# A decoder layer over 16 tiles on one core: rounds replaced by one written-out order, PSUM banks tile by tile

## The chip, the cores and the metric

The kernel runs on one core of a Trainium2 chip. The metric is the device time of one execution in microseconds. Its engines are named as in the profile: PE (TensorE; its weight loads are shown apart as PEld), DVE (VectorE), ACT (ScalarE), POOL (GpSimd) and SP (SyncE, which here only issues transfers).

## The reference, cut to what matters

```python
x = x + attn(layernorm(x), Wq, Wk, Wv, Wo)            # 16 heads of 16, causal, softmax
x = x + xattn(layernorm(x), ctx_2048, mask, ...)      # cross attention; its output is scaled by
                                                      # residual_scale, normalised, times gamma, plus beta
x = x + ffn(layernorm(x), w_gate_up, w_down)          # bitlinear twice: weights rounded to -1, 0, 1 times a
                                                      # scale, activations to 8 bits by their row's maximum;
                                                      # between them silu(a) * b
```

x and ctx_2048 are 32 x 64 x 256 in float32, the hidden width of the feed-forward part is 1024. The rows of all batches are 2048, so there are 16 tiles of 128 rows (two batches of 64 each). The quantised weights need the mean of the absolute values of the whole weight, which is computed on the chip.

## The kernel before, in words

Each tile n passes three stages. Stage A is self attention: statistics and normalisation of the input (`statsA`, `mvA`, `vepsA`, `rstdA`, `xnA`), its transpose, the projections q1, k1 and v1, a causal mask and the scores in four banks of PSUM, their maximum (`negmax`), subtraction (`scA`, in two halves), exponential (`probA`), transposes of the probabilities (`probT`), the mixing of the values (`mix_A`), the division `onA`, a transpose and the output projection, whose sum with the input is `x1`. Stage B is cross attention of the same form, without the maximum: `xnB`, q2, k2, v2, scores, `expB`, a clip on POOL (`probB`), `mix_B`, `onB`, the output projection and then `yD`, `uD`, `x2`. Stage C is the feed-forward part: `xcC`, `amax`, `xrC` (rounded), its transpose, `gate_up` in two halves, tanh, four DVE products into `hh`, two maxima (`hmax`), a chain of one-column instructions (`hsc`), `hr` on ACT, the transpose of it, `hT` on ACT, the down projection and `fin`, which SP stores.

The work is written as rounds. Each engine has a function `body(i)` that `rounds` calls for i from 0 to 40. In it every operation stands at one place, for the tile `n = i - lag` with the operation's own fixed lag: stage A's products run at lag 15, stage B's mostly at 16, stage C's gate and up products at 17 and its down product at 18. So every round in the middle has on each engine the same instructions in the same order, with three or four tiles in flight. The engines run their own queues strictly in the written order and meet at semaphores, one per operation (`need(engine, name, n)` waits until operation `name` of tile n is done). PSUM has 8 banks, and each operation has one bank for all tiles (`V_1`, `PT_0`, `UP_0A` and so on).

What is done once lies between the rounds' first pieces: the constants on POOL, `parameters` on DVE (it needs the small inputs), the sums of absolute weights (`weight_sum`, three instructions on DVE that write `wabs`), the scales (`weight_scales`), and the rounding and quantisation of gate-up and down weights (DVE and ACT; on DVE `quantise` writes `wgu_q` and `wdn_q`). `hold_clock` issues 24 products of constants at the start of PE, which nothing reads. All inputs except two small ones are issued on SP's queue: the tiles 0 and 1 of x, the attention weights, the 2 MB of gate-up and 1 MB of down weights, and behind them the tiles 2 and 3 of x.

Of the kernel before, what the change touches and what calls it, by code (L numbers as in the profile page):

```python
# [14 lines left out]
P = 128  # L15
# [24 lines left out]


XT_A, QK_1, V_1, PT_0, PT_1, PV_A, OT_A, Y_A = 7, 5, 6, 6, 5, 6, 5, 6
XT_B, Q_2, K_2, V_2, PV_B, OT_B, Y_B, XQT = 7, 7, 5, 4, 1, 1, 2, 4
H_T, DOWN, W_SUM, BV_T, BV_Y = 4, 6, 4, 0, 1
SC_A = (0, 1, 2, 3)
SC_B = (4, 5, 6, 7)
UP_0A, UP_0B = 0, 1
UP_1A, UP_1B = 2, 3


def decoder_layer(nc, xs, ctxT, mask, wq1, wk1, wv1, wo1, wq2, wk2, wv2, wo2, vectors, wgu, wdn,
                  out):
    ctx = ExitStack()
    with ctx:
# [29 lines left out]
        xin, ctx_sb = ring("xin", [P, C], copies=4), ring("ctx_sb", [P, CC, P])  # L84
        xnA, xnB = ring("xnA", [P, C]), ring("xnB", [P, C])
        x1, x1b, x2 = ring("x1", [P, C], copies=3), ring("x1b", [P, C]), ring("x2", [P, C], copies=3)
# [19 lines left out]
        th, hh, hr = ring("th", [P, F], copies=1), ring("hh", [P, F]), ring("hr", [P, F], copies=1)  # L106
# [23 lines left out]
        def score_rows(banks):  # L130
# [9 lines left out]
        s_par = sem("parameters_ready")  # L140
# [6 lines left out]
        s_bvt, s_bvc, s_bvw, s_bors = sem("value_bias_turned"), sem("value_bias_copied"), sem("value_bias_projected"), sem("output_bias_ready")  # L147
        names = """
            statsA mvA vepsA rstdA xnA_ready xn_t_A xnT_A_ready k1_done qT_ready v1_done v1_11_ready
            scores1_done negmax_ready sub0_done sub1_done expA0_done expA1_done p_t_0 p_t_1 pT1_ready  # L150
            pvA_done rsumA_ready onA_ready o_t_A oTA_ready yA_done x1_ready statsB mvB vepsB rstdB xnB_ready
            xn_t_B xnT_B_ready q2_done k2_done kT1_ready v2_done stB_done expB_done clip_done pvB_done
            rsumB_ready onB_ready o_t_B oTB_ready yB_done yD_ready statsD mvD vepsD rstdD uD_ready x2_ready
            statsC mvC vepsC rstdC xcC_ready amax_ready xclip_ready xrecip_ready xmul_ready sx2_ready
# [826 lines left out]
```

## Time and profile before

| | us |
|---|---|
| median of 3 runs | 326.51 (326.02 to 327.28) |
| the profiled execution, its own time | 326.56 |
| its span, first to last instruction | 324.8 |
| PE busy, DVE busy, ACT busy | 281.0, 258.1, 213.2 |

The span is what the trace covers, and 1.76 us of the execution's time lie around it. Busy time is the union of an engine's instructions. A product on PE is shown from its start to its modelled end, which overlaps the next one, so the distance from one start to the next start is what it costs.

### The profile page before, as it was taken

The numbers are of one execution on the slowest core, as the hardware profiler recorded it, in microseconds if no ns is written. First come the engines' busy times: TensorE is split into PE (matmuls) and PEld (weight loads), VectorE is DVE, ScalarE is ACT, GpSimd is POOL, SyncE is SP. The second block draws the span as 40 slices with busy tenths as digits, with TensorE's granted clock in tenths as the row PEclk, the third lists the DMA queues.
The fourth block names the chain that finished last, engine by engine and source line by source line (L and its number), as shares of the span: only waits on it lengthen the run. The fifth ranks groups of instructions, "written<-read, shape, count | busy, mean of one in ns | idle before, by whom it ended". The sixth has DMA issues, their size and how long they took to land.

```text
span 324.8 us, 8782 instructions
## 1 busy us (share of the span) xinstructions
PE 281.0 (87%) x3570; PEld 224.7 (69%) x3586; DVE 258.1 (79%) x696; ACT 213.2 (66%) x469; POOL 93.2 (29%) x187
## 2 busy tenths in 40 slices
PE   3738989899999999999999999999999999966333
PEld 3626778687878787869696969687877878744212
DVE  3243999998989898989898989898988979767560
ACT  1232577777787869595959595968787777753212
POOL 7100054232424242424141414142322323232200
PEclk9975899999999999999999999999999999998575
DMA  8930000001010101010101010101001010000000
GB/s 273 420 118 0 16 20 19 18 18 34 16 37 16 34 18 35 16 35 18 34 18 34 19 34 7 42 6 35 18 5 33 0 35 3 18 1 18 0 16 16
DMA packets 8680, 12.63 MB, mean 39 GB/s; under 512 B 1088, under 2 KB 7232, under 8 KB 8384
## 3 DMA queue, kind: packets, MB, share of 16 engines
q1 hardware_dynamic: 8352, 11.54, 10.3%
q8 instruction: 28, 0.46, 0.6%
q10 hardware_dynamic: 288, 0.54, 0.5%
q14 instruction: 12, 0.10, 0.1%
HBM read 9.97 MB, written 2.10 MB: 37 GB/s over the span
## 4 chain that ended last, share of the span: by engine, by line
PE 46%; ACT 37%; DVE 7%; DMA 4%; issue 2%; SPq 2%; POOL 1%; POOLq 0%; ACTq 0%; DVEq 0%
PE psum L449 15%; PE psum L455 10%; PE psum L461 10%; PE psum L491 5%; ACT expB L427 5%; PE psum L483 4%; ACT hT L379 4%; DMA xin<-in_xs 4%; ACT th L419 3%; ACT kbd L362 2%; ACT qbd L389 2%; PE psum L466 2%; ACT probA L413 2%; ACT xnTB L374 2%; ACT kbd L364 2%
## 5 line engine op out<-in xcount | busy, mean ns | idle before, releaser
L260 POOL TENSOR_SCALAR probB<-expB,hi_all 128x1024 f32<-128x1024 f32 x16 | 17.9, 1121 | 106.9 <-ACT expB L427 106.9
L499 PE MATMUL psum<-wgu_q,xqT 128*128 128x512 bf16 x112 | 30.0, 387 | 3.0 <-DVE scA L869 1.0
L362 ACT ACTIVATE kbd<-psum,head 128x256 f32<-128x256 f32 x16 | 7.6, 474 | 30.7 <-PE psum L455 30.7
L330 ACT ACTIVATE oTB<-psum 128x256 f32<-128x256 f32 x16 | 6.1, 384 | 27.5 <-PE psum L461 27.5
L353 ACT ACTIVATE hr<-hh,codedc,hsc 128x1024 f32<-128x1024 f32 x16 | 19.9, 1242 | 5.5 <-DVE hsc L769 5.4
L461 PE MATMUL psum<-ident,probA 128*128 128x128 f32 x128 | 17.6, 283 | 5.8 <-ACT probA L413 5.5
L499 PEld LDWEIGHTS psum<-wgu_q,xqT 128*128 128x128 bf16 x128 | 10.5, 99 | 14.3 <-issue 3.7
L903 DVE SCALAR_TENSOR_TENSOR hh<-th,psum 128x512 f32<-128x512 f32 x16 | 11.0, 688 | 11.1 <-ACT th L419 11.1
L455 PEld LDWEIGHTS psum<-xnTA,wq 128*128 128x128 f32 x128 | 18.4, 209 | 1.8 <-issue 0.9
L461 PEld LDWEIGHTS psum<-ident,probA 128*128 128x128 f32 x128 | 15.1, 146 | 6.6 <-ACT probA L413 5.8
L455 PE MATMUL psum<-xnTB,wq 128*128 128x128 f32 x128 | 18.5, 288 | 1.3 <-ACT xnTB L374 0.8
L854 DVE TENSOR_REDUCE negmax<-psum 128x16 f32<-128x1024 f32 x16 | 19.4, 1213 | 0.0
L491 PEld LDWEIGHTS psum<-vB,probB 128*64 128x64 f32 x512 | 16.2, 138 | 4.6 <-POOL probB L260 4.6
L491 PE MATMUL psum<-vB,probB 128*64 128x34 f32 x512 | 18.0, 225 | 1.5 <-POOL probB L260 1.4
L449 PE MATMUL psum<-wdn_q,hT 128*128 128x256 bf16 x128 | 18.3, 291 | 1.1 <-ACT hT L379 1.1
L455 PE MATMUL psum<-xnTA,wq 128*128 128x128 f32 x128 | 18.7, 294 | 0.6 <-ACT xnTA L344 0.6
L483 PE MATMUL psum<-vA,probT 128*64 128x34 f32 x512 | 18.5, 229 | 0.7 <-ACT probT L321 0.7
L455 PEld LDWEIGHTS psum<-xnTB,wq 128*128 128x128 f32 x128 | 15.5, 191 | 5.1 <-ACT xnTB L374 4.5
L876 DVE SCALAR_TENSOR_TENSOR fin<-psum,hsc,x 128x256 f32<-128x256 f32 x16 | 7.7, 484 | 13.2 <-PE psum L449 13.2
L449 PE MATMUL psum<-wo,oTA 128*128 128x256 f32 x64 | 17.4, 397 | 0.6 <-ACT oTA L339 0.6
L449 PE MATMUL psum<-wo,oTB 128*128 128x256 f32 x64 | 17.5, 398 | 0.5 <-ACT oTB L330 0.5
L483 PEld LDWEIGHTS psum<-vA,probT 128*64 128x64 f32 x512 | 17.1, 143 | 1.1 <-ACT probT L321 1.1
(153 smaller groups left out, 825.9 us busy)
## 6 DMA issues: line engine op xcount, KB each, us to landing
xin<-in_xs SPq DMA_DIRECT2D x16, 128.0 KB, 2.1
ctx_sb<-in_ctxT SPq DMA_DIRECT2D x16, 128.0 KB, 2.3
wgu_f<-in_wgu SPq DMA_DIRECT2D x1, 2048.0 KB, 10.0
out<-fin SPq DMA_DIRECT2D x16, 128.0 KB, 1.7
wdn_f<-in_wdn SPq DMA_DIRECT2D x1, 1024.0 KB, 12.1
vectors_sb<-in_vectors ACTq DMA_DIRECT2D x1, 514.5 KB, 3.9
wq<-in_wq SPq DMA_DIRECT2D x2, 256.0 KB, 8.2
wk<-in_wk SPq DMA_DIRECT2D x2, 256.0 KB, 8.7
```

Source lines behind the costliest of these rows:

```text
L260: pool.tensor_scalar(probB(n)[:], expB(n)[:], hi_all[:, n:n + 1], E_LO, ALU.min, ALU.max)\
L353: act.activation(hr(n)[:], hh(n)[:], ACT.Identity, bias=codedc[:], scale=hsc(n)[:, 2:3])\
L362: act.activation(kbd(n)[:, :, :, 1, :], bank(QK_1)[:, C:2 * C].rearrange("p (c b k) -> p c b k", c=CC, b=NB), ACT.Copy, scale=head[:, 1:2])
L379: act.activation(hT(n)[:], bank_codes(H_T, F).rearrange("p (c t) -> p c t", c=FC), ACT.Copy, bias=-float(CODE))\
L427: act.activation(expB(n)[:], score_banks(SC_B), ACT.Exp, scale=SCALE)\
L449: last = pe.matmul(dst, x[:, c, :], w[:, c, :], start=(c == 0), stop=(c == n - 1))
L455: last = pe.matmul(dst[:, o * P:(o + 1) * P], w[:, c, o * P:(o + 1) * P], x[:, c, :], start=(c == 0), stop=(c == CC - 1))
L461: last = pe.transpose(dst[:, c * P:(c + 1) * P], src[:, c * P:(c + 1) * P], idt[:])
L483: last = pe.matmul(bank(k)[b * S:(b + 1) * S, n * VW:(n + 1) * VW], prob_t[:, n % PC, n // PC, b, :], v[:, b, n, :], start=True, stop=True ...
L491: last = pe.matmul(bank(k)[h * S:(h + 1) * S, n * VW:(n + 1) * VW], prob[:, n % PC, (n // PC) * P + h * S:(n // PC) * P + (h + 1) * S], v[ ...
L499: last = pe.matmul(bank(k), x[:, c, :], wgu_q[:, c, f0:f0 + HALF], start=(c == 0), stop=(c == CC - 1))
L854: dve.tensor_reduce(negmax(n)[:].rearrange("p (r m) -> p r m", r=PC), score_rows(SC_A), AX.X, ALU.max, negate=True)\
```

## The change

There are no rounds any more. On each engine every operation is a small function of a tile, `do_negmax(n)` and the like, and one written-out sequence of calls covers all 16 tiles. The lag between the three stages of a tile differs from tile to tile: stage A runs up to four or five tiles ahead of stage C. The bank of each operation comes from a table with one entry per tile, and where a bank passes from one use to another, a wait stands in PE's sequence. Several buffers that existed once exist twice (`scA`, `probA`, `expB`, `probB`, `probT`, `th`, `hr`), x has six input buffers for four and the context three for two. Each operation has a semaphore of its own. The first inputs are issued on two queues, SP's and ACT's. PE holds its clock with 64 constant products in place of 24 at the start, and with 141 more spread over the end. The products, their shapes and counts are otherwise the same, as are the instructions of DVE, ACT and POOL.

```diff
-XT_A, QK_1, V_1, PT_0, PT_1, PV_A, OT_A, Y_A = 7, 5, 6, 6, 5, 6, 5, 6
+XT_A = (2, 3, 1, 0, 7, 1, 7, 7, 6, 0, 1, 7, 0, 6, 6, 1)
+QK_1 = (2, 1, 2, 1, 6, 1, 0, 6, 4, 7, 7, 0, 7, 6, 0, 2)
...
-        xin, ctx_sb = ring("xin", [P, C], copies=4), ring("ctx_sb", [P, CC, P])
+        xin, ctx_sb = ring("xin", [P, C], copies=6), ring("ctx_sb", [P, CC, P], copies=3)
-        scA, probA = ring("scA", [P, PC, CC * P], copies=1), ring("probA", [P, PC, CC * P], copies=1)
+        scA, probA = ring("scA", [P, PC, CC * P]), ring("probA", [P, PC, CC * P])
...
         def _(sp):
-            sp.dma_start(xin(0)[:], xs[0]).then_inc(x_loaded[0], 16)
-            for n, src in (("wq1", wq1), ("wk1", wk1), ("wv1", wv1)):
-                sp.dma_start(w_sb[n][:], src).then_inc(s_w[n], 16)
...
-            for n in (2, 3):
-                sp.dma_start(xin(n)[:], xs[n]).then_inc(x_loaded[n], 16)
+            load_x(0)
+            load("wk1", w_sb["wk1"], wk1)
+            load_x(1)
+            load("wk2", w_sb["wk2"], wk2)
+            load("wo1", w_sb["wo1"], wo1)
+            load("wq2", w_sb["wq2"], wq2)
+            load_x(2)
+            load_x(3)
+            load("wgu", wgu_f, wgu)
+            load("wdn", wdn_f, wdn)
+            sp.dma_start(ctx_sb(2)[:], ctxT[2]).then_inc(ctx_loaded[2], 16)
...
+            do_ldx(4); do_ldx(5); do_ldc(3); do_ldx(6); do_ldx(7); do_ldc(4); do_ldx(8); do_ldc(5); do_ldx(9)
...
         @block.scalar
         def _(act):
+            load("wq1", wq1)
+            load("wv1", wv1)
+            act.dma_start(ctx_sb(0)[:], ctxT[0]).then_inc(ctx_loaded[0], 16)
+            load("wv2", wv2)
...
         @block.tensor
-            hold_clock(24, 3)
+            hold_clock(24, 7)
+            hold_clock(40, 7)
+            do_k2(0); do_v2(0); do_xn_t_A(0); do_xn_t_A(1); do_q1(0); pe.wait_ge(sems["xnT_A_ready"], 2); do_v1(0)
...
+            do_xq_t(14); do_up0(14); pe.wait_ge(sems["fin_ready"], 13); do_up1(14)
+            hold_clock(14, 6)
+            do_h_t(13)
...
         @block.vector
+            def do_negmax(n):
+                dve.wait_ge(sems["scores1_done"], n + 1)
+                dve.tensor_reduce(negmax(n)[:].rearrange("p (r m) -> p r m", r=PC), score_rows(SC_A[n]), AX.X, ALU.max,
+                                      negate=True)\
+                    .then_inc(sems["negmax_ready"], 1)
...
+            do_statsA(2); do_statsA(3); do_mvA(2); do_mvA(3); do_statsA(4); do_xnA(2); do_mvA(4); do_xnA(3)
+            do_negmax(0); do_statsA(5); do_sub0(0); do_sub1(0)
```

The order of instructions shows what this moves. First PE at its start, before the change (`ctx_sb` is the context's tile, `causal_q` the mask, `probA` the probabilities):

```order
L505 MATMUL psum<-identb 128x128 x24
L603 MATMUL psum<-ident,bv_sides 128x128 x2
L461 MATMUL psum<-ident,xnA 128x128 x2
L455 MATMUL psum<-xnTA,wq 128x128 x4
L466 MATMUL psum<-causal_q,identb 128x256 x4
L455 MATMUL psum<-xnTA,wk 128x128 x4
L449 MATMUL psum<-wv,xnTA 128x256 x2
L474 MATMUL psum<-kbd,qT 64x128 x16
L461 MATMUL psum<-ident,xnA 128x128 x2
L461 MATMUL psum<-ident,probA 128x128 x8
```

And PE at its start with the change:

```order
L672 MATMUL psum<-identb 128x128 x64
L622 MATMUL psum<-ctx_sb,wk 128x128 x4
L616 MATMUL psum<-wv,ctx_sb 128x256 x2
L628 MATMUL psum<-ident,xnA 128x128 x4
L622 MATMUL psum<-xnTA,wq 128x128 x4
L616 MATMUL psum<-wv,xnTA 128x256 x2
L622 MATMUL psum<-xnTA,wk 128x128 x4
L622 MATMUL psum<-xnTA,wq 128x128 x4
```

The cross attention's k2 and v2 of tile 0 and the projections of tiles 0 and 1 stand ahead of the first scores. Next DVE at the place of the first `negmax`, before the change (numbers behind names are buffers, those of `xin` here the tile):

```order
L889 TENSOR_SCALAR xnA_1<-xin_1,mvA_1,rstdA_1 128x256
L908 BN_STATS statsA_0<-xin_2 128x6
L738 BN_AGGR mvA_0<-statsA_0 128x2
L854 TENSOR_REDUCE negmax_0<-psum 128x16
L867 TENSOR_TENSOR scA_0<-psum,negmax_0 128x512
```

And the same place with the change:

```order
L1030 BN_STATS statsA_0<-xin_2 128x6
L1030 BN_STATS statsA_1<-xin_3 128x6
L1037 BN_AGGR mvA_0<-statsA_0 128x2
L1037 BN_AGGR mvA_1<-statsA_1 128x2
L1030 BN_STATS statsA_0<-xin_4 128x6
L1044 TENSOR_SCALAR xnA_0<-xin_2,mvA_0,rstdA_0 128x256
L1037 BN_AGGR mvA_0<-statsA_0 128x2
L1044 TENSOR_SCALAR xnA_1<-xin_3,mvA_1,rstdA_1 128x256
L1049 TENSOR_REDUCE negmax_0<-psum 128x16
```

Ahead of the first maximum now stand the statistics of tile 4, where those of tile 2 stood. Last PE at its end, before the change, from the scores of stage B for tile 15 on (`hr` is the rounded hidden row, `wdn_q` the down weight):

```order
L474 MATMUL psum<-qbd,kT 64x128 x16
L499 MATMUL psum<-wgu_q,xqT 128x512 x4
L491 MATMUL psum<-vB,probB 64x34 x16
L461 MATMUL psum<-ident,onB 128x128 x2
L449 MATMUL psum<-wo,oTB 128x256 x2
L461 MATMUL psum<-identb,hr 128x128 x8
L461 MATMUL psum<-identb,xrC 128x128 x2
L449 MATMUL psum<-wdn_q,hT 128x256 x8
L499 MATMUL psum<-wgu_q,xqT 128x512 x8
L461 MATMUL psum<-identb,hr 128x128 x8
L449 MATMUL psum<-wdn_q,hT 128x256 x8
```

And PE at its end with the change:

```order
L616 MATMUL psum<-wdn_q,hT 128x256 x8
L628 MATMUL psum<-identb,xrC 128x128 x2
L666 MATMUL psum<-wgu_q,xqT 128x512 x8
L672 MATMUL psum<-identb 128x128 x32
L628 MATMUL psum<-identb,hr 128x128 x8
L672 MATMUL psum<-identb 128x128 x15
L616 MATMUL psum<-wdn_q,hT 128x256 x8
L672 MATMUL psum<-identb 128x128 x18
L628 MATMUL psum<-identb,hr 128x128 x8
L672 MATMUL psum<-identb 128x128 x15
L616 MATMUL psum<-wdn_q,hT 128x256 x8
```

The rows on `identb` alone are the constant products. The first two rows are the down product of tile 13 and the transpose of tile 15. So the gate-up products of tile 15 now come ahead of the down product of tile 14, where they came behind it.

## Rows read from the trace of the kernel before

**Rows 1.** The page, busy time of each engine

```profile
...
PE 281.0 (87%) x3570; PEld 224.7 (69%) x3586; DVE 258.1 (79%) x696; ACT 213.2 (66%) x469; POOL 93.2 (29%) x187
...
```

**Rows 2.** Stretches: length, busy by engine, granted clock, DMA share, GB/s

```profile
...
66.00:98.00 32.00, 31.24 (x436) 25.48 (x437) 28.30 (x81) 24.69 (x55) 9.91 (x19) 1.00 0.09 27
...
```

**Rows 3.** PE in order of time: start us, us, what, idle before

```profile
...
2.46 2.74 PE L505 MATMUL psum<-identb 128*128 128x128 bf16 x24 [2.46 <-POOL roundc L232]
...
22.59 1.97 PE L461 MATMUL psum<-ident,probA 128*128 128x128 f32 x8 [5.54 <-ACT probA L413]
...
50.09 1.05 PE L455 MATMUL psum<-xnTA,wq 128*128 128x128 f32 x8
...
```

**Rows 4.** PE in order of time, one round in the middle

```profile
...
133.86 1.05 PE L455 MATMUL psum<-xnTA,wq 128*128 128x128 f32 x8
134.75 0.60 PE L466 MATMUL psum<-causal_q,identb 128*128 128x256 bf16 x4
...
136.09 1.03 PE L449 MATMUL psum<-wv,xnTA 128*128 128x256 f32 x4
136.95 0.61 PE L461 MATMUL psum<-identb,hr 128*128 128x128 bf16 x8
...
140.32 0.27 PE L461 MATMUL psum<-identb,xrC 128*128 128x128 bf16 x2
140.43 1.04 PE L449 MATMUL psum<-wdn_q,hT 128*128 128x256 bf16 x8
...
142.35 0.69 PE L474 MATMUL psum<-qbd,kT 32*64 32x128 f32 x32
142.97 1.04 PE L499 MATMUL psum<-wgu_q,xqT 128*128 128x512 bf16 x4
144.23 0.44 PE L461 MATMUL psum<-ident,xnA 128*128 128x128 f32 x2 [0.21 <-ACT expB L427]
144.50 1.04 PE L461 MATMUL psum<-ident,probA 128*128 128x128 f32 x8
145.47 1.13 PE L491 MATMUL psum<-vB,probB 128*64 128x34 f32 x32
146.42 1.11 PE L483 MATMUL psum<-vA,probT 128*64 128x34 f32 x32
...
```

**Rows 5.** PE in order of time, the end

```profile
...
268.00 1.05 PE L455 MATMUL psum<-xnTA,wq 128*128 128x128 f32 x8
...
320.18 1.89 PE L449 MATMUL psum<-wdn_q,hT 128*128 128x256 bf16 x8 [1.12 <-ACT hT L379]
```

**Rows 6.** DVE in order of time, the first 66 us

```profile
...
19.39 0.43 DVE L908 BATCH_NORM_STATS2 statsA<-xin 128x6 f32<-128x256 f32 x1 [7.81 <-DMA xin<-in_xs]
...
27.85 2.27 DVE L704 TENSOR_REDUCE wabs<-wgu_f 128x1 f32<-128x2048 f32 x1
...
47.48 1.22 DVE L717 TENSOR_SCALAR wgu_q<-wgu_f 128x2048 bf16<-128x2048 f32 x1
...
```

**Rows 7.** A stretch of 2 us while the inputs land

```profile
...
8.00:10.00 2.00, 0.85 (x4) 0.58 (x4) 1.79 (x8) 0.12 (x1) 0.93 (x5) 1.00 1.12 460
...
```

**Rows 8.** DVE by line and shape: count, busy us, mean ns, idle before

```profile
...
L854 DVE TENSOR_REDUCE negmax<-psum 128x16 f32<-128x1024 f32 x16 | 19.4, 1213 | 0.0
...
L867 DVE TENSOR_TENSOR scA<-psum,negmax 128x512 f32<-128x512 f32 x16 | 10.9, 684 | 0.1
...
L743 DVE TENSOR_TENSOR onA<-psum,rsumA 128x256 f32<-128x256 f32 x16 | 6.8, 424 | 0.1
...
```

**Rows 9.** DVE in order of time, its last instruction

```profile
...
322.11 0.48 DVE L876 SCALAR_TENSOR_TENSOR fin<-psum,hsc,x 128x256 f32<-128x256 f32 x1 [5.29 <-PE psum L449]
```

**Rows 10.** POOL in order of time, the first 60 us

```profile
...
27.91 0.57 POOL L269 TENSOR_TENSOR rstdA<-vepsA,nhalf 128x1 f32<-128x1 f32 x1
...
42.99 1.12 POOL L260 TENSOR_SCALAR probB<-expB,hi_all 128x1024 f32<-128x1024 f32 x1 [8.67 <-ACT expB L427]
...
47.55 1.92 POOL L269 TENSOR_TENSOR rstdA<-vepsA,nhalf 128x1 f32<-128x1 f32 x1
...
```

More of the change, by code:

```diff
@@ L173, in landed @@
                 eng.wait_ge(slots[n % len(slots)], 16 * (n // len(slots) + 1))
-        def rounds(body):
-            for i in range(NT + 25):
-                body(i)
         block = ctx.enter_context(nc.Block())
@@ new lines, in do_oTB, with do_xqT @@
+            def do_oTB(n):
+                act.wait_ge(sems["o_t_B"], n + 1)
+                act.activation(oTB(n)[:].rearrange("p h (b q) -> p b h q", b=NB),
+                                   bank(OT_B[n], C).rearrange("p (b h q) -> p b h q", b=NB, h=2), ACT.Copy)\
+                    .then_inc(sems["oTB_ready"], 1)
+            def do_xqT(n):
+                act.wait_ge(sems["xq_t"], n + 1)
+                act.activation(xqT(n)[:], bank_codes(XQT[n], C).rearrange("p (c t) -> p c t", c=CC), ACT.Copy, bias=-float(CODE))\
+                    .then_inc(sems["xqT_ready"], 1)
@@ new lines, in _ @@
+            do_pT1(1); do_v1_10(2); do_v1_11(2); do_qT(3); do_oTA(1)
+            act.wait_ge(s_wrecip, 1)
+            act.activation(wdn_f[:], wdn_f[:], ACT.Identity, bias=roundc[:], scale=wrecip[:, 1:2])\
+                .then_inc(s_dround, 1)
+            do_xnT_B(0); do_kbd1(3); do_v1_11(3); do_v1_10(3); do_kbd0(3); do_v1_01(3); do_v1_00(3); do_qbd00(0)
+            do_qbd01(0); do_qbd11(0); do_qbd10(0)
+            act.wait_ge(s_wrecip, 1)
+            act.activation(wgu_f[:, 1], wgu_f[:, 1], ACT.Identity, bias=roundc[:], scale=wrecip[:, 0:1])\
+                .then_inc(s_wround1, 1)
@@ new lines, in do_v2, with do_stB @@
+            def do_v2(n):
+                if n == 0:
+                    pe.wait_ge(s_w["wv2"], 16)
+                landed(pe, ctx_loaded, n)
+                project(bank(V_2[n], C), ctx_sb(n), w_sb["wv2"])\
+                    .then_inc(sems["v2_done"], 1)
+            def do_stB(n):
+                pe.wait_ge(sems["kT0_ready"], n + 1)
+                pe.wait_ge(sems["kT1_ready"], n + 1)
+                pe.wait_ge(sems["qbd00_ready"], n + 1)
+                pe.wait_ge(sems["qbd10_ready"], n + 1)
+                [scores(SC_B[n], kT(n), qbd(n), c, True) for c in range(CC)][-1]\
+                    .then_inc(sems["stB_done"], 1)
@@ new lines, in do_pvB, with do_o_t_B, do_yB @@
+            def do_pvB(n):
+                pe.wait_ge(sems["clip_done"], n + 1)
+                mix_B(PV_B[n], probB(n), vB(n))\
+                    .then_inc(sems["pvB_done"], 1)
+            def do_o_t_B(n):
+                pe.wait_ge(sems["onB_ready"], n + 1)
+                transposes(bank(OT_B[n]), onB(n)[:].rearrange("p b n d -> p (b n d)"), NB, ident)\
+                    .then_inc(sems["o_t_B"], 1)
+            def do_yB(n):
+                if n == 0:
+                    pe.wait_ge(s_w["wo2"], 16)
+                pe.wait_ge(sems["oTB_ready"], n + 1)
+                project(bank(Y_B[n], C), oTB(n), w_sb["wo2"])\
+                    .then_inc(sems["yB_done"], 1)
@@ new lines, in _ @@
+            do_k1(0); do_q1(1); pe.wait_ge(sems["v1_01_ready"], 1); do_mask(0)
+            pe.wait_ge(s_par, 1)
+            for h in range(2):
+                last = pe.transpose(bank(BV_T)[:, h * P:(h + 1) * P], bv_sides[:, h], ident[:])
+            last.then_inc(s_bvt, 1)
+            do_scores0(0); do_k1(1); do_scores1(0)
+            pe.wait_ge(s_bvc, 1)
+            pe.wait_ge(s_w["wo2"], 16)
+            project(bank(BV_Y, C), bvT, w_sb["wo2"]).then_inc(s_bvw, 1)
+            do_v1(1); pe.wait_ge(sems["qT_ready"], 2); do_xn_t_A(2); do_k2(1); pe.wait_ge(sems["sub1_done"], 1)
```

1426 lines of the change are left out of this document (832 added, 594 removed).

## The prediction, made before the changed kernel ran

> **What bounds the kernel now.** I read the page first: PE is busy for 281.0 us of a span of 324.8, DVE for 258.1, ACT for 213.2 [rows 1]. That says PE, but as an average. The stretches say where: in the middle, from 66 to 98 us, PE is busy 31.24 of 32 us at a granted clock of 1.00, and DVE 28.30 [rows 2]. So idle time lies at the two ends.
>
> PE in order of time gives three parts. The first product of q1 for tile 2 starts at 50.09 [rows 3], that for tile 15 at 268.00 [rows 5]: 13 rounds in 217.9 us, 16.77 each. The last 56.8 us follow.
>
> How much of a round is work? From one start to the next where nothing waits, a product of 256 columns in float32 (v1) costs 136.95 - 136.09 = 0.86, although its own row says 1.03: 0.17 is the pipeline's tail. By start to start, or by duration less 0.17 [rows 4]: four projections of the v1 kind 3.44, four of the q1 kind (1.05) 3.52, masks 0.43, two sets of scores at 0.62 1.24, four pairs of transposes at 0.27 1.08, probabilities' transposes 0.97, `mix_B` 0.95, `mix_A` 0.94, gate and up 2 x 0.87, down 0.87, transpose of `hr` 0.44, that of `xrC` 0.11. Sum 15.73 us for a tile. So a round that the idle column shows as nearly full (one gap, 0.21) leaves 1.04 us unused.
>
> All tiles need 16 x 15.73 = 251.7, and the single products (value bias, weight sums) I estimate at 1.5: 253.2 us. Of this, 13 rounds hold 204.5. In the last 56.8 us I count, from q1 of tile 15 on, nearly 1.8 tiles' worth, 27.7 us: 29.1 are not work. The first 50.09 us hold the rest, 21.0. The kernel is thus PE-bound in the middle and bound by chains of latency at both ends, with half clock on top: the probabilities' transposes at 22.59 us take 1.97 after 5.54 us of idling [rows 3], for 1.04 in the middle [rows 4], and the last down product takes 1.89 [rows 5] for 1.04.
>
> **The change part by part: the fill.** DVE first. Before, it stands at `statsA` until x's tile 2 lands at 19.39, behind all weights [rows 6]. The new order puts `statsA` of tile 4 ahead of the first `negmax`, and x's tile 4 is also behind all weights, with 0.26 MB more ahead of it. At the stretch's 460 GB/s that is 0.6 us [rows 7]. I take 20.1. So the new queue for a third of the inputs brings nothing to DVE. The data stream was full from one queue; what it brings is the weights for k2 and v2 at PE's start.
>
> The Trainium skill says so as well, in "DMA: Bandwidth & Descriptors", section "Issuing engines are not separate DMA queues": starting transfers from several engines saves only their sequencers' time. By it the sum stays; were the rate instead doubled by a second queue, the stall would end some 8 us sooner.
>
> From 20.1 DVE's order is packed up to `onB` of tile 0: three `negmax` at 1.21, six `scA` halves at 0.68 [rows 8], three weight sums at 2.27, rounding and five quantising instructions, of which a 2048-wide one takes 1.22 [rows 6], 7.7 together, some 21 instructions of 256 columns at 0.42 less their overlap, 7.8, and ten small ones, 1.6. Sum 31.7 us: `onB` is done at 51.8, say 52. PE stands in wait for it there (`o_t_B`, and `stB` of tile 1 ahead of it). What PE has behind it then is read from its new order: k2 three times, q1 and k1 four times, q2 twice (13 x 0.88 = 11.4), eight of the v1 kind 6.9, ten pairs of transposes 2.7, three masks 1.3, four score sets 2.5, three tiles' probabilities 2.9 and `mix_A` 2.8, one `mix_B` 0.95, singles 1.5. Sum 33.0. Before, 21.0 were done at 50.09, so 22.8 at 52. **Gain 10.2 us.**
>
> The fill has PE about one quarter idle, in pieces under 2 us by this reckoning. Before, the halved pace follows the wait of 5.54 us, and at 50.09 q1's row is at full pace with 1.05 [rows 3]. I cost the clock at nothing, with 40 more constant products at the start as its cover. If the cover fails, a stretch like the one at 22.59 returns: 6 us of work doubled, 6 us.
>
> **The middle.** PE has 253.2 - 33.0 = 220.2 us of products left at 52. Until the last 27.7 that is 12.2 tiles' worth. How much of the 1.04 us a tile goes is not in the trace: nothing (1.04 kept, 12.7 us in all) and everything (0 kept) are the bounds. Reasons for less: waits of PE for ACT or DVE at fixed places can be filled by another tile's products, as more tiles are in flight and score and probability buffers are doubled. Reason for some: DVE needs about 14.8 of the 16.77 [rows 2], so it too will be nearly full, and two full queues in fixed order stall each other. I take half, 6.3 us kept. Before, 13.4 were unused in the 13 rounds. **Gain 7.1.**
>
> DVE is the check on this. At 52 it has 258.1 - 39 = 219 us left (31.7 plus some 7 before 20.1), and with about 0.6 us a tile of gaps between dependent instructions 226. Its last maximum and scale come 6.5 us ahead of the end (`hr`, transposes, `hT`, down, `fin`, store). 52 + 226 + 6 gives 284. That is below PE's figure, so PE stays the bound by a little.
>
> **The drain.** 29.1 us are not work before. The new order ends with tiles 12 to 15 of stage C interleaved, and 141 constant products where it expects to wait. At half of the 0.114 us each that the 24 at the start cost [rows 3], that is 8.0 us if the clock is up. From `fin`'s start to the end are 2.7 us [rows 9]. For waits beyond these, at the last tile's chain, I estimate 4. Sum 14.7. **Gain 14.4 us**, of which I put about 5 down to the half clock of the last 5 us of work, since the last down product takes 1.89 for 1.04 [rows 4, 5].
>
> **POOL.** Its instructions are the same, but `rstdA` took 1.92 beside a quantising DVE instruction, for 0.57 otherwise [rows 10]. Now three quantisations follow one another, and `probB` of tile 0 falls beside them: 1.35 later, covered since `onB` waits behind the quantisations on DVE anyway. Cost 0; without the cover 1.4.
>
> **The sum**: 52 + 220.2 + 6.3 + 14.7 = 293.2 us of span, against 50.1 + 204.5 + 13.4 + 27.7 + 29.1 = 324.8 before. The profiled execution had 1.76 around its span (326.56), which is at the median, 326.51. **Predicted: 295 us.**
>
> **The rivals.** *Locked order*: the unused microsecond stays (6.4 more), and the clock falls in the fill (up to 6) or one of the two: 301 to 308, say 304. For it: near-full DVE and PE, and a fixed order laid down against durations that need not be the real ones. Against: a round's order is just as fixed.
>
> *Almost nothing kept*: the middle is dense and the last chain lies under its constant products: 52 + 220.2 + 8.0 + 2.7 + 1.8 = 285; with a fill that starts a little sooner 283.
>
> *The lags do not shorten the end* (the change doesn't do what it says): four tiles of stage C remain for the end, and their chains on DVE and ACT make PE wait as before. Then 14.4 comes back: 309 to 310. The order shows the interleaving, so I give it little.
>
> *Slower, by POOL and DVE on one port*: `probB` takes 1.12 on POOL [rows 10]. In the new order it meets other DVE instructions in each tile, normalisations that read SBUF among them. If POOL's work, 93.2 / 16 = 5.8 us a tile [rows 1], held DVE for its length, DVE's 284 grows by up to 12.2 x 5.8 = 71. It decides above (324.8 - 284) / 12.2 = 3.3 us a tile: at 4 us it gives 333 and a time of 335. For it: 1.92 against 0.57. Against: the page's total of DVE and the 0.57 of the plain case [rows 1, 10] leave little room for such locks before.
>
> The Trainium skill has the rule in "SBUF — State Buffer": the pair of ports that DVE and GpSimd share is an exclusive lock, and whoever comes second blocks. By it the small case here (1.35 us) and the large one are the same mechanism.
>
> **How the numbers follow.** Forecast (288 to 299) 0.50; almost nothing kept (283 to 288) 0.16; locked order (299 to 308) 0.20; end not shortened (308 to 313) 0.05; slower 0.06; elsewhere, between 313 and no change or under 283, 0.03. The range that leaves out no more than 2 in 10: 285 to 305. About half a per cent, 1.6 us, is what a measurement of this kernel can tell from no change. Faster by more 0.92, within it 0.02, slower 0.06.
>
> **What would show it.** DVE's wait for x ends near 20, and `onB` of tile 0 near 52. The first x1 to the last should lie at about 16.2 us a tile. PE busy at full clock after 298; the constant products at the end near 0.057 us each. The forecast is wrong if PE idles over 1 us a tile in the middle (then look at which engine releases it), if the granted clock falls between 20 and 50, or if rows of DVE get longer beside `probB`.

## The result and the profile after

The changed kernel takes **315.95 us** (median of 4 runs, 315.68 to 316.39) against 326.89 (326.02 to 327.88) on the same chip: ratio 0.9666, 95% interval 0.9633 to 0.9698. The direction was forecast; the size was not: 295 was predicted, with 285 to 305 as the range. The profiled execution took 316.13, its span 314.3. A second set of runs of the same kernel, beside the experiments 7, 8 and 10, gave 315.02 (312.93 to 315.59), ratio 0.9628 (0.9581 to 0.9675), span 312.9. The kernel before scattered in that work from 324 to 330, so small differences below are read against these two medians and not from ratios alone. The experiments 1 to 6, 9 and 11 ran on two other chips without the changed kernel beside them, so a difference of about one microsecond between medians is not safe there. A few runs fell in a slower state (one of experiment 8 at 327.43, one of experiment 10 at 320.15, some of the kernel before), and the medians given leave them out.

The page after, busy time of each engine, answers to [rows 1]:

```profile
PE 290.5 (92%) x3746; PEld 236.2 (75%) x3767; DVE 249.1 (79%) x696; ACT 214.0 (68%) x469; POOL 89.7 (29%) x187
```

PE is busy 9.5 us more than before: 176 more instructions show, most of them constant products. The stretches after (columns as in [rows 2]):

```profile
20.00:36.00 16.00, 10.58 (x112) 8.68 (x111) 12.10 (x18) 6.36 (x16) 1.68 (x4) 0.79 0.06 20
66.00:98.00 32.00, 30.20 (x371) 24.30 (x372) 28.59 (x89) 25.97 (x58) 8.75 (x19) 1.00 0.06 18
100.00:132.00 32.00, 31.93 (x487) 26.57 (x482) 24.67 (x68) 23.94 (x56) 10.95 (x21) 1.00 0.09 27
275.00:290.00 15.00, 12.60 (x165) 9.26 (x165) 14.51 (x43) 9.53 (x18) 5.66 (x11) 0.94 0.03 10
290.00:305.00 15.00, 12.33 (x129) 9.33 (x130) 13.46 (x46) 6.75 (x9) 1.88 (x4) 0.95 0.05 19
```

Three things stand there. From 20 to 36 us PE is busy for two thirds and the clock is not full. In the middle PE is nearly full (30.20, later 31.93 of 32). From 275 to 305 DVE is busy 28.0 of 30 us; whether it bounds there is asked below.

**The fill.** DVE in order of time, after, its wait for tile 4 and `onB` of tile 0 (answers to [rows 6]):

```profile
22.66 0.43 DVE L1030 BATCH_NORM_STATS2 statsA<-xin 128x6 f32<-128x256 f32 x1 [6.63 <-DMA xin<-in_xs]
...
23.94 1.22 DVE L1049 TENSOR_REDUCE negmax<-psum 128x16 f32<-128x1024 f32 x1
...
52.06 1.50 DVE L1024 TENSOR_SCALAR wgu_q<-wgu_q 128x2048 bf16<-128x2048 bf16 x1
...
55.94 0.42 DVE L1101 TENSOR_TENSOR onB<-psum,rsumB 128x256 f32<-128x256 f32 x1
```

And PE at the same time:

```profile
23.55 0.41 PE L628 MATMUL psum<-ident,xnA 128*128 128x128 f32 x2 [2.65 <-DVE xnA L1044]
...
26.74 1.03 PE L633 MATMUL psum<-causal_q,identb 128*128 128x256 bf16 x4 [1.89 <-DVE scA L1060]
...
28.79 1.97 PE L628 MATMUL psum<-ident,probA 128*128 128x128 f32 x8
30.55 1.83 PE L622 MATMUL psum<-xnTA,wq 128*128 128x128 f32 x8
```

DVE's wait ends at 22.66, not 20.1. PE then has two holes of 2.65 and 1.89 us, and behind the second nearly six us at the lower of its two clock levels, 1.2 GHz (granted 0.51 from 26.74 to 32.30): q1 takes 1.83 for 1.05. `onB` of tile 0 starts at 55.94, not near 52.

**The middle.** PE in order of time, after, where the two halves of the scores stand apart:

```profile
103.92 0.44 PE L628 MATMUL psum<-ident,onA 128*128 128x128 f32 x2
104.29 0.47 PE L641 MATMUL psum<-kbd,qT 32*64 32x128 f32 x16
104.69 0.44 PE L628 MATMUL psum<-ident,xnA 128*128 128x128 f32 x2
105.06 0.47 PE L641 MATMUL psum<-kbd,qT 32*64 32x128 f32 x16
105.47 0.44 PE L628 MATMUL psum<-ident,onB 128*128 128x128 f32 x2
105.74 1.03 PE L616 MATMUL psum<-wo,oTA 128*128 128x256 f32 x4
```

And its weight loads (PEld) at that place:

```profile
104.29 0.23 PEld L641 LDWEIGHTS psum<-kbd,qT 32*64 32x64 f32 x16 [0.17 <-issue]
104.69 0.20 PEld L628 LDWEIGHTS psum<-ident,xnA 128*128 128x128 f32 x2 [0.17 <-issue]
...
105.63 0.73 PEld L616 LDWEIGHTS psum<-wo,oTA 128*128 128x128 f32 x4
```

No row of PE shows a wait, which alone says little, since the modelled ends of its rows can cover a short one. Yet a pair of transposes costs 0.37 from start to start, twice (103.92 to 104.29, 104.69 to 105.06), where it costs 0.27 between products of its own shape (105.47 to 105.74). The loads say why. Where the tile shape stays (105.63), the next weights are loaded ahead. Where it changes, 128*128 to 32*64 and back, PEld stands for 0.17 us with nothing to wait for, and its load begins only with the product. Shapes are in the rows of [rows 4] too: 128*128 for most, 32*64 for scores, 128*64 for `mix_A` and `mix_B`. In its whole program PE changes shape (a switch, below) 98 times before and 137 times after.

**The end.** PE in order of time, after (answers to [rows 5]):

```profile
288.82 1.91 PE L616 MATMUL psum<-wdn_q,hT 128*128 128x256 bf16 x8
...
310.57 1.05 PE L616 MATMUL psum<-wdn_q,hT 128*128 128x256 bf16 x8 [0.28 <-ACT hT L539]
```

The last down product is at full pace, as forecast, and DVE's last `fin` starts at 311.66.

**The account, by the prices of [rows 4].** These prices give the work of a stretch; what its length holds beyond that is unused. At 52 us 29.0 us of products are done (33.0 forecast). From 52 to 266.3 us, 196.3 us of products take 214.3: 18.0 are unused (6.3 forecast), 3.8 of them idle in PE's rows. The last 48.0 us hold 27.9: 20.1 are not work (14.7 forecast). 4.0 + 11.7 + 5.4 = 21.1 us, the distance from 293.2 to 314.3.

### The profile page after: what moved, and what is told of

Same layout as the page of the kernel before. It is cut to its first block, busy times and chain, and to the rows that moved or that the text cites. A ratio compares the mean times of both kernels' runs of the same rounds, so it can differ in the third digit from the quotient of the medians.

```text
span 314.3 us, 9331 instructions
## 1 busy us (share of the span) xinstructions
PE 290.5 (92%) x3746; PEld 236.2 (75%) x3767; DVE 249.1 (79%) x696; ACT 214.0 (68%) x469; POOL 89.7 (29%) x187
## 4 chain that ended last, share of the span: by engine, by line
PE 57%; DVE 18%; ACT 13%; DMA 5%; issue 3%; SPq 2%; POOL 1%; DVEq 0%; ACTq 0%
PE psum L616 16%; PE psum L622 12%; PE psum L628 9%; PE psum L666 5%; DMA xin<-in_xs 5%; PE psum L641 5%; PE psum L650 4%; PE psum L658 4%; DVE negmax L1049 2%; ACT hr L534 2%; PE psum L633 2%; ACT hT L539 1%; DVE hh L1186 1%; SPq L198 1%; DVE hh L1201 1%
## 5 line engine op out<-in xcount | busy, mean ns | idle before, releaser
L666 PE MATMUL psum<-wgu_q,xqT 128*128 128x512 bf16 x107 | 27.7, 379 | 3.6 <-ACT xqT L518 1.4
L539 ACT ACTIVATE hT<-psum 128x1024 bf16<-128x1024 int16 x16 | 16.4, 1023 | 7.3 <-PE psum L628 6.9
L666 PEld LDWEIGHTS psum<-wgu_q,xqT 128*128 128x128 bf16 x128 | 11.5, 98 | 12.2 <-ACT xqT L518 1.3
L315 POOL TENSOR_SCALAR vepsD<-mvD 128x1 f32<-128x1 f32 x16 | 4.6, 288 | 56.1 <-DVE mvD L1117 56.1
L628 PE MATMUL psum<-ident,probA 128*128 128x128 f32 x128 | 19.3, 286 | 0.7 <-ACT vB L493 0.6
L658 PEld LDWEIGHTS psum<-vB,probB 128*64 128x64 f32 x512 | 16.2, 138 | 4.8 <-POOL probB L310 1.5
L306 POOL TENSOR_TENSOR x1b<-x,vectors_sb 128x256 f32<-128x256 f32 x16 | 11.7, 731 | 27.6 <-DVE x L1076 15.9
L507 ACT ACTIVATE expB<-psum 128x1024 f32<-128x1024 f32 x16 | 16.4, 1024 | 2.8 <-PE psum L641 2.6
L622 PE MATMUL psum<-ctx_sb,wk 128*128 128x128 f32 x128 | 17.5, 280 | 0.5 <-DMA wk<-in_wk 0.5
L672 PE MATMUL psum<-identb 128*128 128x128 bf16 x205 | 15.7, 244 | 2.5 <-POOL roundc L258 2.5
L622 PE MATMUL psum<-xnTA,wk 128*128 128x128 f32 x128 | 17.4, 279 | 0.0
```

Source lines behind the costliest of these rows:

```text
L507: act.activation(expB(n)[:], score_banks(SC_B[n]), ACT.Exp, scale=SCALE)\
L539: act.activation(hT(n)[:], bank_codes(H_T[n], F).rearrange("p (c t) -> p c t", c=FC), ACT.Copy, bias=-float(CODE))\
L622: last = pe.matmul(dst[:, o * P:(o + 1) * P], w[:, c, o * P:(o + 1) * P], x[:, c, :], start=(c == 0), stop=(c == CC - 1))
L628: last = pe.transpose(dst[:, c * P:(c + 1) * P], src[:, c * P:(c + 1) * P], idt[:])
L658: last = pe.matmul(bank(k)[h * S:(h + 1) * S, n * VW:(n + 1) * VW], prob[:, n % PC, (n // PC) * P + h * S:(n // PC) * P + (h + 1) * S], v[ ...
L666: last = pe.matmul(bank(k), x[:, c, :], wgu_q[:, c, f0:f0 + HALF], start=(c == 0), stop=(c == CC - 1))
```

## The experiments

My theory: in the middle PE bounds, and each change of tile shape is work that my price list lacked; the fill is set by tile 4's late transfer, with the clock behind it; the drain by DVE. The rivals: the fixed order's waits for other engines bound the middle and shapes cost nothing; the low clock alone makes the fill's loss.

**1. The price of a switch by itself.** Behind the last down product of the changed kernel:

```
+            for _ in range(24):
+                hold_clock(8, 7); score_block(1)        # one half of a tile's scores
+            hold_clock(192, 7); score_block(24)
+            for _ in range(16):
+                hold_clock(8, 7); mix_A(6, probT(15), vA(15))
+            hold_clock(128, 7)
+            for _ in range(16):
+                mix_A(6, probT(15), vA(15))
```

> The kernel after, with four stretches of idle-data matmuls put behind TensorE's last product, so that the cost of a switch between forms of matmul is read by itself, with nothing to wait for: (a) 24 times 8 full products (128x128) and a block of 8 scores (32 rows by 64 columns), so 47 switches, (b) the same 192 full products and then the same 192 scores, 1 switch; (c) and (d) the same with 16 blocks of 8 full products and a mix of A (128x64), 31 switches against 1. My theory (a switch costs about 0.11 us, because the weights of the first matmul of the other form are not loaded ahead): (a) is about 5 us longer than (b), and (c) about 3.4 us longer than (d). The rival (switches are immaterial, the middle waits for other engines in the fixed order): (a) and (b), (c) and (d) differ by under 1 us. The output is computed as before; the kernel is longer by these stretches, and its time isn't compared.

(The text on record miscounts: a block is 16 scores and a mix 32 small products, so 384 and 512 in all.) PE in order of time, the two stretches with scores:

```profile
309.99 0.61 PE L672 MATMUL psum<-identb 128*128 128x128 bf16 x8
310.53 0.47 PE L641 MATMUL psum<-kbd,qT 32*64 32x128 f32 x16
...
332.94 10.89 PE L672 MATMUL psum<-identb 128*128 128x128 bf16 x192
343.77 2.99 PE L641 MATMUL psum<-kbd,qT 32*64 32x128 f32 x192
347.82 2.09 PE L641 MATMUL psum<-kbd,qT 32*64 32x128 f32 x128 [1.07 <-issue]
351.28 1.20 PE L641 MATMUL psum<-kbd,qT 32*64 32x128 f32 x64 [1.37 <-issue]
352.41 0.62 PE L672 MATMUL psum<-identb 128*128 128x128 bf16 x8
```

Alternating: 24 pairs in 332.94 - 309.99 = 22.95 us, 0.956 a pair. Grouped: 8 full products are (343.77 - 332.94) / 24 = 0.451, and 16 scores, without the two gaps, (8.64 - 2.44) / 24 = 0.258; together 0.709. A pair has two switches, so one costs **0.12 us**. This leaves out the two gaps of 1.07 and 1.37 us in the grouped scores, which no switch explains. The mixes follow at once; the same view, the grouped stretch:

```profile
378.17 7.32 PE L672 MATMUL psum<-identb 128*128 128x128 bf16 x128
385.42 15.13 PE L650 MATMUL psum<-vA,probT 128*64 128x34 f32 x512
```

Alternating (378.17 - 352.41) / 16 = 1.610; grouped 7.25 / 16 + 15.13 / 16 = 1.399. **0.11 us** for one switch. (a) and (b) differ by 5.9 us without the gaps and by 3.5 with them, (c) and (d), which have none, by 3.4: the theory's size, not the rival's.

The Trainium skill has the rule, in "TensorEngine Tiling (Array Packing)", section "Key Properties": a change of tiling mode, not of the tile alone, drains TensorE. The trace agrees: the load behind a change begins only with its product, 0.17 us late at the place in the middle shown above, and a change costs 0.11 to 0.12.

**2. The halves of the scores together** (in the changed kernel, for all tiles; 116 switches for 137). One line of the order as an example:

```
-            do_scores0(0); do_k1(1); do_scores1(0)
+            do_scores0(0); do_scores1(0); do_k1(1)
```

> The kernel after, with the second half of every tile's scores of A directly behind the first half, as in the kernel before; whatever stood between them on TensorE comes behind both. TensorE then changes between forms of matmul 116 times for 137. My theory (a switch costs about 0.11 us of TensorE's own time, and TensorE bounds the middle): 2.3 us less (21 times 0.11), so ratio to before about 0.959 for 0.967 of after; between 1 and 3.5 us less. The rival that waits in the fixed order bound the middle: no change within 0.5 us, or slower, since onA and its chain of the neighbour come later. The rival of the slow clock in the fill: no change.

Measured 313.41 us (313.02 to 313.82), 1.6 and 2.5 less than the two medians of the changed kernel; ratio 0.9596 (0.9555 to 0.9636). At the place shown above:

```profile
103.47 0.44 PE L628 MATMUL psum<-ident,onA 128*128 128x128 f32 x2
103.84 0.69 PE L641 MATMUL psum<-kbd,qT 32*64 32x128 f32 x32
104.47 0.44 PE L628 MATMUL psum<-ident,xnA 128*128 128x128 f32 x2
...
104.96 1.03 PE L616 MATMUL psum<-wo,oTA 128*128 128x256 f32 x4
```

The same products from `onA` to `yA` take 104.96 - 103.47 = 1.49 us, for 105.74 - 103.92 = 1.82 in the changed kernel. Two switches fewer, 0.33 less; that is more than the 0.24 of experiment 1, and the rest is not split. Over the whole middle it is less. The stretch from `yA` of tile 2 to that of tile 15 is a steady measure, with 211.4 us in both profiles of the changed kernel; here it is 209.9. It holds 17 of the 21 switches, so 0.08 to 0.09 us for each.

**3. The halves apart, in the kernel before** (98 to 128 switches):

```
+                n = i - 15
+                if live(n):
+                    need(pe, "qT_ready", n)
+                    scores(SC_A, qT(n), kbd(n), 0, False)
                 n = i - 16
                 if live(n):
                     need(pe, "xnB_ready", n)
                     transposes(bank(XT_B), xnB(n), CC, ident)\
                         .then_inc(sems["xn_t_B"], 1)
                 n = i - 15
                 if live(n):
-                    need(pe, "qT_ready", n)
-                    scores(SC_A, qT(n), kbd(n), 0, False)
                     scores(SC_A, qT(n), kbd(n), 1, False)\
```

> The kernel before, with the 4 transposes of xnB moved from ahead of the scores of A to between their two halves: two more switches of form in each of 15 rounds (128 for 98), nothing else changed on any engine. My theory: 30 times 0.11 = 3.3 us, less what the wait of a round hides; as the rounds idle only some 1.04 us each, behind other products, I expect 1.5 to 3.3 us more than before (ratio 1.005 to 1.010). The rival (switches immaterial, cross-engine waits bound the rounds): within 0.5 us of before (ratio 1.000), or less since the scores start earlier.

Measured 332.43 us (331.85 to 333.31), 5.1 more than the kernel before beside it (327.29); ratio 1.0185 (1.0136 to 1.0234). One round of it:

```profile
131.71 0.44 PE L461 MATMUL psum<-ident,onB 128*128 128x128 f32 x2
...
138.52 0.47 PE L474 MATMUL psum<-kbd,qT 32*64 32x128 f32 x16
138.92 0.44 PE L461 MATMUL psum<-ident,xnB 128*128 128x128 f32 x2
139.29 0.47 PE L474 MATMUL psum<-kbd,qT 32*64 32x128 f32 x16
...
148.77 0.44 PE L461 MATMUL psum<-ident,onB 128*128 128x128 f32 x2
```

From `onB`'s transposes to the next it takes 17.06 us; before it was 16.77. The round has no slack to hide two switches: 0.29 a round, and 15 rounds give 4.4 of the 5.1 us. That is more than expected, and more than 30 switches at 0.12, 3.6. The edit is not clean: the transposes of `xnB` now also come later, and q2, which needs them copied by ACT (`xnTB`), waits for the copy. Its weight loads, first before, then here:

```profile
138.43 0.97 PEld L455 LDWEIGHTS psum<-xnTB,wq 128*128 128x128 f32 x8 [0.26 <-ACT xnTB L374]
139.83 0.97 PEld L455 LDWEIGHTS psum<-xnTB,wq 128*128 128x128 f32 x8 [0.31 <-ACT xnTB L374]
```

The second half of the scores takes 139.83 - 139.29 = 0.54 to q2's start, for 0.40 of the first half. So this run bears the direction out, not the price.

**4. More products in the middle** (in the changed kernel):

```
                 pe.wait_ge(sems["xqT_ready"], n + 1)
+                if 2 <= n <= 11:
+                    hold_clock(8, UP_0[n][0])
                 gate_up(UP_0[n][0], UP_0[n][1], xqT(n), 0)\
```

> The kernel after, with 8 idle-data products (128x128, no wait, results unused) ahead of the first half of the up product of tiles 2 to 11: 80 of them, at 0.055 us each 4.4 us of TensorE time more in the middle and nothing else. If TensorE bounds the middle: 3.8 to 4.6 us more than after (ratio about 0.980 for 0.967). If the fixed order's waits for other engines bound it, these products lie in their holes: under 1.5 us more.

Measured 318.68 us (317.05 to 318.88): 2.7 and 3.7 more than the two medians; ratio 0.9705 (0.9649 to 0.9761). From `yA` of tile 2 to that of tile 15 it took 214.7 us, for 211.4. One block takes 0.44 us, from 140.16 to the start of gate and up at 140.60. Of the 4.4 us of ten blocks 3.4 come through there, a little less than the 3.8 to 4.6 expected: PE bounds the middle nearly everywhere, and the rest fell into its holes (3.8 us in all).

**5. Less VectorE work in the middle** (the row maxima of the hidden layer of tiles 3 to 10 are taken over 64 of 512 columns):

```
-hh(n)[:, 0 * HALF:1 * HALF]
+hh(n)[:, 0 * HALF:0 * HALF + (64 if 3 <= n <= 10 else HALF)]
```

> The kernel after, with the two reductions to the maximum of each row of the hidden layer taken over 64 of 512 columns for tiles 3 to 10 (the rest of the maximum is left out): some 8 us less VectorE work in the middle, 1 us per tile, nothing else changed. If TensorE with its switches bounds the middle: within 0.7 us of after (315.9, ratio 0.967). If waits for VectorE bound it: up to 8 us less, ratio down to 0.943.

Measured 314.52 us (314.29 to 315.89), 1.4 and 0.5 less than the two medians; ratio 0.9598 (0.9544 to 0.9652). Eight us of work taken off DVE give at most one and a half. `yA` of tile 2 to that of tile 15: 210.9, for 211.4, so half a microsecond of the eight. The rival of waits for DVE in the middle is out. Waits for ACT were not tested in the same way.

**6. Input tiles 4 and 5 ahead of the feed-forward weights** (in the changed kernel, on SyncE's queue; DVE gets the wait for `wgu` that it so far had through tile 4):

```
             load_x(3)
+            load_x(4)
+            load_x(5)
             load("wgu", wgu_f, wgu)
...
-            do_ldx(4); do_ldx(5); do_ldc(3)
+            do_ldc(3)
```

> The kernel after, with the transfers of input tiles 4 and 5 put back to where the kernel before has them on SyncE's queue, ahead of the feed-forward weights (and a wait for those weights ahead of their first sum on VectorE). If the fill's loss comes from VectorE standing in statistics of tile 4 while the tile's transfer comes after the 3 MB of weights (it landed at 22.7 us, and the first maximum of masked scores came at 23.9): the first negmax comes near 17.5 to 20 us, onB(0) about 2 to 4 us earlier, and the kernel takes 2 to 4 us less (ratio 0.955 to 0.961 for 0.967). If the fill is bound by the slow clock or by the chain of the first tiles itself: within 0.7 us of after. If the weights, 1.3 us later on the queue, then hold the quantisation: slower by about that.

(One clause of it is wrong: the kernel before does not have tiles 4 and 5 there. It loads tile 4 only once tile 0 is through, and stands in wait for tile 2.) Measured **307.31 us** (306.68 to 307.98), 8.6 and 7.7 less; ratio 0.9409 (0.9367 to 0.9450): twice what I expected. DVE, and the stretch of the fill:

```profile
17.78 1.22 DVE L1051 TENSOR_REDUCE negmax<-psum 128x16 f32<-128x1024 f32 x1 [1.67 <-PE psum L643]
...
48.83 0.42 DVE L1103 TENSOR_TENSOR onB<-psum,rsumB 128x256 f32<-128x256 f32 x1
```

```profile
20.00:36.00 16.00, 15.02 (x191) 12.55 (x197) 13.96 (x24) 10.63 (x26) 2.27 (x5) 1.00 0.06 20
```

The first maximum waits for PE, not for a transfer, and comes 6.2 us sooner. PE's two holes are gone, and so is the low clock. At 52 us 35.0 us of products are done, for 29.0.

**7. The clock of the fill alone** (in the changed kernel, 45 and 32 constant products in PE's two holes; they overwrite part of the projected value bias, so a bias term of the output is changed):

```
-do_xn_t_A(2); do_k2(1); pe.wait_ge(sems["sub1_done"], 1)
+hold_clock(45, 7); do_xn_t_A(2); do_k2(1); hold_clock(32, 7); pe.wait_ge(sems["sub1_done"], 1)
```

> The kernel after with 45 and 32 idle-data products put into TensorE's two early holes (2.65 us ahead of the transposes of xnA of tile 2, and 1.89 us ahead of the second mask), where TensorE waits for VectorE's late tile 4; VectorE and all transfers are as in after. They take 2.5 and 1.8 us, so hardly more than the holes. It parts the loss of the fill in two: if the low clock behind the holes (0.79 granted from 20 to 36 us) is on the path, the products from 27 to 33 us run at full pace and the kernel takes 2 to 3.5 us less than after. If VectorE's late start alone sets the fill, since VectorE's order is packed from 23 us on: within 0.7 us of after.

Measured 312.07 us (311.86 to 313.53), 3.0 less than the 315.02 of the same set; ratio 0.9556 (0.9508 to 0.9603). PE there:

```profile
27.27 1.32 PE L628 MATMUL psum<-ident,probA 128*128 128x128 f32 x8
28.42 1.06 PE L622 MATMUL psum<-xnTA,wq 128*128 128x128 f32 x8
```

So of the some 8 us that the early transfers give, 3 are the clock behind the holes; the other 5 are put down to DVE's late start by difference alone.

**8. The same edit in the kernel before**: input tiles 2 and 3 ahead of `wv2`, `wo1` and the feed-forward weights.

```
+            for n in (2, 3):
+                sp.dma_start(xin(n)[:], xs[n]).then_inc(x_loaded[n], 16)
             for n, dst, src in (("wv2", w_sb["wv2"], wv2), ("wo1", w_sb["wo1"], wo1), ("wgu", wgu_f, wgu),
```

> The kernel before with the transfers of input tiles 2 and 3 moved ahead of the weights wv2, wo1 and the feed-forward weights on SyncE's queue, nothing else. VectorE then does not stand in the statistics of tile 2 from 14 to 19.4 us. If that stall sets the fill of before as tile 4's sets that of after: the first negmax some 3 to 5 us earlier and 3 to 6 us less than before, ratio 0.982 to 0.991, so that most of what the early transfers give has nothing to do with the new order. If the rounds of before make the fill wait elsewhere (PE at the low clock from 20 to 36 us): within 1 us of before.

Measured 322.69 us (322.53 to 326.20), 4.5 less than the kernel before beside it (327.21); ratio 0.9892 (0.9835 to 0.9950). Its DVE:

```profile
17.78 1.22 DVE L854 TENSOR_REDUCE negmax<-psum 128x16 f32<-128x1024 f32 x1 [5.75 <-PE psum L474]
```

Both kernels had an input tile behind the weights on the path. With that taken away on both sides, the new order is 322.69 - 307.31 = 15.4 us ahead, more than the 10.9 and 12.2 that the change as made gives in its two sets. The two differ in their clock as well: from 20 to 36 us it is 0.79 here and 1.00 in experiment 6. How much of the 15.4 that makes is not shown.

**9. Less VectorE work at the end** (the same cut of the maxima as in 5, for tiles 12 to 15: `64 if n >= 12 else HALF`).

> The same cut of the two reductions, for tiles 12 to 15 alone (the rest of the maximum is left out): some 4.3 us less VectorE work, nearly all of it behind 266 us. If the drain is bound by VectorE (28 us busy of 30 between 275 and 305): 2.5 to 4 us less than after, ratio 0.955 to 0.959. If it is bound by the chain of each tile through ScalarE and TensorE, of which these reductions are a part only once or twice: 0.5 to 1.5 us less. If by the idle-data products that are put between the last tiles: nothing.

Measured 314.24 us (312.58 to 315.93), 1.7 and 0.8 less; ratio 0.9582 (0.9530 to 0.9633). The chain of waits in it, a piece of the end:

```profile
296.02 1.05 PE psum L616 x8
...
297.65 1.91 PE psum L666 x8
```

The same chain in the second profile of the changed kernel runs mostly through DVE from 274 to 292 us, then for nine us through handovers between PE and ACT, and through DVE again from 301 to 306:

```profile
290.17 0.59 DVE hmax L1211
...
293.00 1.05 PE psum L666 x4
...
294.82 1.14 ACT hr L534
...
301.17 0.69 DVE hh L1201
```

From `yA` of tile 15 to the end it takes 39.3 us, for 39.9 in that second profile: of 4.3 us taken off DVE 0.6 come through in the drain, and the profiled run, the fastest of six, had gained the rest earlier. So the theory of a drain bound by DVE, for which 2.5 to 4 us were expected, missed. The result lies nearest to the other case written down for this run, 0.5 to 1.5 us for each tile's chain through ACT and PE. DVE is full there, but what it gives back is soon taken by these handovers.

**10. The end without its constant products** (all eight stretches, 141 products, left out).

> The kernel after without the ten stretches of idle-data products from tile 12's up product on (8 in all lie between the last tiles' products), so that TensorE does only work of the reference there. They take 7.8 us of TensorE's time in the last 40 us. If they lie on the path, or the drain is bound by TensorE: up to 4 us less. If the drain is bound by VectorE and ScalarE and the clock is what they hold up: the granted clock falls below 1 in the windows from 285 on, the products take longer (0.86 us ones 1.7 us), and the kernel takes 2 to 6 us more. If both cancel: within 0.5 us of after.

Measured 317.37 us (314.89 to 317.94), 2.4 more than 315.02; ratio 0.9689 (0.9634 to 0.9744). PE's last rows:

```profile
307.25 1.01 PE L628 MATMUL psum<-identb,hr 128*128 128x128 bf16 x8 [1.25 <-ACT hr L534]
309.37 1.89 PE L616 MATMUL psum<-wdn_q,hT 128*128 128x256 bf16 x8 [1.12 <-ACT hT L539]
```

The last down product takes 1.89 us again, for 1.05 with the constant products; the granted clock from 305 to 315 us is 0.54, for 0.95 in the second profile of the changed kernel. The products at the end cost nothing that one gets back; they hold the clock, and are worth about 2.4 us. Of these the profiled run, one of the faster ones, shows 1.2, from `yA` of tile 15 to the end (41.2 for 39.9).

**11. Both edits that helped, together** (2 and 6).

> Both edits at once: the halves of the scores together and input tiles 4 and 5 ahead of the feed-forward weights. If the middle is bound by TensorE's own work with a price per switch of form, the two gains add: 8.6 us of the early tiles and 2.5 to 3.3 us of the joined halves less than after, some 304 to 305 us, ratio 0.930 to 0.935. If the joined halves only saved because they filled a hole that the late tile 4 made: 307 us, ratio 0.941.

Measured **305.75 us** (304.93 to 307.68); ratio 0.9320 (0.9272 to 0.9369), the best of all, though a little above the 304 to 305 expected. That is 1.6 less than with the early transfers alone. `yA` of tile 1 to that of tile 15 takes 228.9 us, for 231.1 with 6 alone; from tile 2 on it is 209.9 for 211.3, the same 1.4 us as in experiment 2. So the 21 switches are worth some 2 us, 0.1 each. Part of that is lost again at the end of its profiled run, where the clock from 275 to 290 us is 0.89, for 1.00 in 6.

## Why the prediction missed

**The step that failed is the middle's:** "How much of the 1.04 us a tile goes is not in the trace", and then half of it taken as gained. I called the 1.04 us unused, took it for waits that another tile's products could fill, and costed every product by its shortest distance to the next. That distance was read where the shape stays. A round before has six changes of shape, at 0.11 to 0.12 some 0.7 us. About 0.2 of it stands in the price list already, since its 0.62 for a set of scores was read between two changes, and 32 scores by themselves take 0.52 (experiment 1). So some 0.5 of the 1.04 are switches, and 0.21 are visible idle. The 0.5 is work of PE, and no order gets it back except by having fewer changes. The new order has some nine a tile (111 between 52 and 266.3 us), since it puts other products between the halves of the scores and between the mixes. By the list the 12.5 tiles' worth of work in that stretch would have left 13.0 us unused at the old 1.04; it left 18.0. The 36 more changes make 4.3 of these 5.0. Nothing was won: a tile takes 17.2 us there (214.3 x 15.73 / 196.3) for 16.77, not 16.2. The row was there to see: PE's shapes are printed in [rows 4], and 1.04 us less 0.21 had no releaser. The sign that I had set for the middle, 16.2 us a tile from the first x1 to the last, could not have told: it came out at (273.03 - 38.73) / 15 = 15.6, by the starts of `yA`. The first one now starts later (38.73 for 30.16), and stage A then runs ahead of the others.

**The fill: right mechanism, wrong size.** Tile 4 is what DVE stands for, and two queues brought no more data: 340 GB/s over the first 20 us, for 328 before. The trace agrees with the Trainium skill, "DMA: Bandwidth & Descriptors", section "Issuing engines are not separate DMA queues": transfers started by several engines run on the same 16 DMA engines. But the wait ended 2.6 us later than the 20.1 that I put down, and `onB` of tile 0 came 3.9 later than at 52. From 8 to 10 us the inputs came at 396 GB/s, where I used the 460 of [rows 7]. DVE's order from there was not packed either: it stands 1.10 us ahead of `xnA` at 36.43 and 0.76 ahead of `x1` at 39.80, both times for PE. And "I cost the clock at nothing" failed: PE's pieces of idling were 2.65 and 1.89, not all under 2, and the low clock took 3.0 (experiment 7). I had named its price, 6, and left it out. In products that is 4.0 us less at 52 than forecast.

**The drain: gained 9.0, not 14.4.** The constant products (141 at 0.057) and the last `fin` were as counted: 8.0 and 2.6. "For waits beyond these, at the last tile's chain, I estimate 4" is the term that failed; they come to 9.5. I had looked at the last tile's chain alone and had tested DVE by its total (284 us). The path of the second profile goes from 274 us on in turn through a DVE that is full and through handovers between PE and ACT, for four tiles; no run parts the two. Some 1.4 of the 9.5 are the low clock around 290 us of that profile: the second profile has 312.9 without it.

**POOL and DVE.** The small case may have been there: `wgu_q` took 1.50 at 52.06, beside POOL's `probB`, for 0.69 at 45.44. "Cost 0" does not hold for it, since it lies on DVE's own way to `onB` at 55.94; it is 0.8 us there. DVE's total fell from 258.1 to 249.1 and POOL's from 93.2 to 89.7: no lock of size, and the rival at 335 was out.

**The rivals.** "Locked order" had the period unchanged and the clock falling in the fill; that is what the times look like, but its reason (DVE and PE stalling each other) is against experiments 4 and 5. Its place was right, its mechanism not, and its 301 to 308 too low, as the drain kept more and the period even grew. *The lags do not shorten the end* is out, with 9.0 us gained there, and so is *almost nothing kept*.

What stays open: some 3.5 us of the middle's 18.0, which neither the 3.8 of visible idle nor the switches hold (13.3, of which 2.6 stand in the list with its 26 sets of scores); the price of a switch inside the kernel, which came out between 0.08 (experiment 2) and 0.15 (experiment 3, with a wait for ACT in it); and how the drain's 9.5 us split between DVE's chain, the switches and the handovers.

## What to carry to other kernels

Where an engine's rows are dense and its period is still longer than the sum of its parts, the rest need not be a wait that reordering fills. Look for what each neighbour costs the next: count the changes of TensorE's tile shape, price them from one place where the shape changes and one where it stays (and see that the price list itself was not read across a change), and keep products of one shape together when an order is written out. And before a new order is judged, look at what the first operation on the path waits for: here an input tile behind 3 MB of weights cost 8 us, and the 21 switches that could be taken back some 2.

## What the runs showed of the hardware

- A change between 128x128 products and 32x64 ones costs 0.12 us, between 128x128 and 128x64 ones 0.11, at full clock and with no wait (experiment 1). The load behind a change begins only with its product; beside scores PEld stands for 0.17 us there.
- Scores of 32 rows by 64 columns run at 0.016 us each when 64 to 192 follow one another (experiment 1), a third of the 0.056 of a 128x128 product in bfloat16.
- In a run of 384 equal scores PE stood twice, for 1.07 us behind 192 of them and for 1.37 behind 128 more, with nothing to wait for in the trace. The runs don't show why.
- Constant products in an idle stretch are cheap cover for the clock: 77 of them in two holes gave 3.0 us back (experiment 7), and the 141 at the end are worth 2.4 (experiment 10).
